# Three message blocks for each node group of a graph network, on one core: another tiling of the sums, of z and of y

## The chip, the core and the metric

The kernel runs on one core of one Trainium2 chip. The metric is device time in microseconds (us) of one execution, as the median of several. The engines are PE (TensorE, with its weight loads listed apart as PEld), DVE (VectorE), ACT (ScalarE), POOL (GpSimd) and SP (SyncE, which here only issues transfers). SP, ACT and POOL each have DMA queues of their own.

## What is computed

A graph of N = 50000 nodes with 128 features and E = 25000 edges, sorted by destination. Two convolutions, a residual and a norm, then an edge and a node MLP, a residual and a norm:

```python
def spline_conv(x, src, dst, u, W, root, bias):
    h = jnp.einsum('nd,kdo->kno', x, W)
    msg = (1.0 - u)[:, None] * h[0][src] + u[:, None] * h[1][src]
    agg = jax.ops.segment_sum(msg, dst, num_segments=n)      # divided by max(count, 1)
    return agg + x @ root + bias
x1 = spline_conv(x, src, dst, u, W1, root1, b1)
y  = layernorm(x + spline_conv(x1, src, dst, u, W2, root2, b2))
h  = relu(concat(y[src], edge_attr) @ W1a + b1a) @ W1b + b1b
agg = segment_sum(h, dst) / max(count, 1)
out = layernorm(y + relu(concat(y, agg, u_glob) @ W2a + b2a) @ W2b + b2b)
```

All data are float32. Products that must stay exact are made in one of two ways: as fp32 matmuls, which PE does in two passes (the profile counts each pass), or from a high and a low part in the rounded type fp32r, as hi·hi + lo·hi + hi·lo.

## The kernel before

The nodes lie in 98 groups of 512, the edges in 98 groups of 256. There are three passes, `first_phase`, `second_phase` and `third_phase`. Each is a software pipeline: `run_steps` calls one function `step(g, n)` per engine, with g the edge group of the step and n = g − LAG the node group (LAG 8 in the first two passes). The first 24 steps and the last ones are written out, those between are a loop of 8. Each engine runs its own list in the order of its own `step`, and semaphores hold the lists together. Nothing else sets the order.

**Edges.** POOL copies a group's source indices (`src_now`, L359) and gathers two tiles of rows with indirect transfers (L370). PE transposes them and multiplies them with the two weight matrices (L293 and L304 in pass 2; L293 and `split_product`, L257, in pass 1). ACT and DVE mix the halves with the weights 1−u and u over the count (L334, L346). SP stores the messages in edge order.

**Sums.** Since the edges are sorted, the messages of 128 nodes lie next to each other, nearly always in at most 128 rows. For a node group SP loads four windows of 128 message rows (`load_windows`), whose first rows were worked out in the prologue (`start_row`). DVE compares each row's destination with the node numbers (`make_onehot`, L454), and PE multiplies window by one-hot. In pass 1 a message row carries 1/count and its destination beside the 128 features; POOL reads both out of the window (`rel_all` L649, `inv_all` L651), and makes the windows' high part (L652), DVE their low part (L748). If a block held over 128 messages or the edges weren't sorted, a general path would run (passes without joined loops, and `sum_messages`); here the joined path runs.

**Pass 1** makes x1 (first convolution) and z = x + x1·root2 + what belongs to it. Per step PE does: four transposes of x (L662), the edge transposes, the root product in three fp32r passes, eight products of windows with one-hots (L677, L678), the edge products, four transposes of x1 (L688) and x1·root2 (L693). ACT copies the transposed x to `nodeT_hi` (L713), DVE makes `nodeT_lo` (L751), and adds x to the root2 product (L742).

**Pass 2** gathers x1, makes the messages of the second convolution, and adds in one PSUM bank the bias (L801), z by a product with the identity (L803), and the four windows' sums (L806). DVE and ACT do the norm (L487, L494, L503, L523). ACT's queue loads z and stores y, through a view that takes 512 B pieces (`tile_nodes`); the view `four_nodes` takes four consecutive rows, 2 KB, per partition.

**Pass 3** transposes attributes and gathered y rows, runs the edge MLP, sums its messages with a one-hot that carries 1/count (four `tensor_scalar`, L462, and L966 on PE), and runs the node MLP and the norm.

## Time and profile before

| | us |
|---|---|
| median of 3 runs | 1751.06 |
| fastest and slowest of them | 1748.01, 1755.45 |
| the profiled execution | 1747.66 |
| its span, first to last instruction | 1745.5 |

| engine | busy us | share of the span |
|---|---|---|
| PE | 1610.5 | 92% |
| PEld | 1454.5 | 83% |
| DVE | 1180.2 | 68% |
| ACT | 1030.9 | 59% |
| POOL | 894.8 | 51% |

The times come from the profile of one execution; what lies around the span (2.2 us here) is start and end. Shares over the whole span mix three passes with different limits, so the passes are looked at one by one. A busy time is that of an engine's records; records of PE overlap a little, so the distance between the starts of two groups of matmuls tells what they cost, not the sum of their durations.

### The profile page before, as it was taken

Reading aid. Unit: us, or ns where it says so; the run is one execution under the profiler, and the core shown is the slowest. Engines: PE = TensorE matmul, PEld = TensorE weight load, DVE = VectorE, ACT = ScalarE, POOL = GpSimd, SP = SyncE. Lnnn points to the kernel's source line nnn. Section 1 sums busy time; section 2 is a strip of 40 time slices with the busy share of each in tenths; the row PEclk is TensorE's granted clock in tenths of the full one; section 3 lists DMA queues with packets and bytes.
Section 4 is the critical chain, followed back from the end, with each engine's and each line's share of the span. In section 5 each row is a group of like instructions: output and inputs, shape, how many; then the busy total and the mean of one; then the engine's idle time right before and its main releaser. Section 6 shows DMA issues by size and latency. Waiting matters only on the chain. (4 is left out here: it accounts for less than half of the span.)

```text
span 1745.5 us, 45395 instructions
## 1 busy us (share of the span) xinstructions
PE 1610.5 (92%) x11379; PEld 1454.5 (83%) x11406; DVE 1180.2 (68%) x3980; ACT 1030.9 (59%) x2556; POOL 894.8 (51%) x1295
## 2 busy tenths in 40 slices
PE   2799999999959898998589999999999999999997
PEld 1699999999947676766389999999999999999986
DVE  3788888888727687878546666666666666666665
ACT  0466666666527676777545666666666666666655
POOL 4587777778368666663074443333333333333211
PEclk9899999999969999999899999999999999999999
DMA  2599999999859999999754444444444444444431
GB/s 74 140 305 296 310 309 309 307 305 312 288 163 279 293 292 292 311 305 291 210 173 126 139 134 141 135 137 135 135 135 135 135 135 135 135 136 138 129 114 61
DMA packets 422667, 350.59 MB, mean 201 GB/s; under 512 B 46544, under 2 KB 350354, under 8 KB 422578
## 3 DMA queue, kind: packets, MB, share of 16 engines
q1 hardware_dynamic: 268738, 206.70, 39.0%
q10 hardware_dynamic: 135024, 104.30, 18.4%
q0 software_dynamic: 18816, 38.57, 8.1%
q8 instruction: 35, 0.57, 0.1%
q14 instruction: 54, 0.44, 0.1%
HBM read 207.83 MB, written 141.56 MB: 200 GB/s over the span
## 5 line engine op out<-in xcount | busy, mean ns | idle before, releaser
L915 POOL TENSOR_TENSOR node_in<-node_in,b2b_bc 128x512 f32<-128x512 f32 x98 | 126.4, 1290 | 468.1 <-PE banks L946 468.0
L370 POOL DMA_INDIRECT erows<-x_tab,src_now x196 | 202.8, 1035 | 74.6 <-issue 45.2
L370 POOL DMA_INDIRECT erows<-in_x_dram,src_now x196 | 206.4, 1053 | 50.7 <-issue 45.2
L503 ACT ACTIVATE std<-mv,eps 128x4 f32<-128x4 f32 x196 | 58.1, 297 | 289.6 <-DVE mv L494 198.9
L370 POOL DMA_INDIRECT erows<-y_tab,src_now x196 | 199.6, 1018 | 47.1 <-issue 45.5
L334 ACT ACTIVATE part<-banks,omu_mean 128x128 f32<-128x128 f32 x392 | 122.5, 363 | 162.1 <-PE banks L304 104.6
L1065 DVE TENSOR_TENSOR aggT_lo<-banks,aggT_hi 128x512 fp32r<-128x512 f32 x98 | 67.8, 692 | 148.8 <-ACT aggT_hi L1025 148.8
L1049 DVE TENSOR_TENSOR edgeT_lo<-banks,edgeT_hi 128x512 fp32r<-128x512 f32 x98 | 67.8, 692 | 139.8 <-ACT edgeT_hi L1008 139.8
L523 ACT ACTIVATE done<-val,nmr,rstd 128x128 f32<-128x128 f32 x392 | 161.0, 491 | 0.0
L346 DVE SCALAR_TENSOR_TENSOR mess<-banks,u_mean,part 128x128 f32<-128x128 f32 x392 | 118.8, 344 | 56.2 <-ACT part L334 55.2
L994 PE MATMUL banks<-w2b,node_hid 128*128 128x128 f32 x784 | 151.4, 275 | 1.0 <-DVE val L1061 1.0
L995 PE MATMUL banks<-w2b,node_hid 128*128 128x128 f32 x784 | 151.6, 275 | 0.0
L523 ACT ACTIVATE done<-banks,nmr,rstd 128x128 f32<-128x128 f32 x392 | 148.0, 475 | 0.1
L806 PEld LDWEIGHTS banks<-window,onehot 128*128 128x128 f32 x784 | 105.4, 196 | 48.0 <-issue 48.0
L994 PEld LDWEIGHTS banks<-w2b,node_hid 128*128 128x128 f32 x784 | 126.2, 191 | 9.9 <-ACT node_hid L1033 1.1
L1033 ACT ACTIVATE node_hid<-banks,c_col 128x512 f32<-128x512 f32 x196 | 123.0, 679 | 5.1 <-PE banks L257 5.1
L293 PE MATMUL banks<-ident,erows 128*128 128x128 f32 x392 | 79.1, 285 | 48.3 <-issue 21.9
L995 PEld LDWEIGHTS banks<-w2b,node_hid 128*128 128x128 f32 x784 | 119.0, 192 | 0.0
L257 PE MATMUL banks<-edgeT_hi,w1a_hi 128*128 128x256 f32 x392 | 118.4, 302 | 0.5 <-ACT edge_hid L1021 0.5
L720 ACT ACTIVATE x1T<-banks,b_col 128x512 f32<-128x512 f32 x98 | 67.5, 688 | 87.1 <-PE banks L678 86.0
L462 DVE TENSOR_SCALAR onehot<-node_iota_u,rel_all,inv_all 128x128 f32<-128x128 f32 x392 | 114.7, 356 | 4.0 <-issue 3.9
L359 POOL COPY src_now<-src_all 128x2 int32 (+1 forms) x297 | 58.8, 199 | 112.5 <-DMA y_tab<-done 57.4
(185 smaller groups left out, 5004.8 us busy)
## 6 DMA issues: line engine op xcount, KB each, us to landing
window<-messages SPq DMA_DIRECT2D x784, 64.0 KB
window<-messages SPq DMA_DIRECT2D x392, 65.0 KB
node_in<-in_x_dram SPq DMA_DIRECT2D x98, 256.0 KB, 4.2
x_tab<-val ACTq DMA_DIRECT2D x98, 256.0 KB
z_tab<-done ACTq DMA_DIRECT2D x98, 256.0 KB
node_in<-z_tab ACTq DMA_DIRECT2D x98, 256.0 KB
y_tab<-done ACTq DMA_DIRECT2D x98, 256.0 KB
node_in<-y_tab SPq DMA_DIRECT2D x98, 256.0 KB, 2.6
```

The costliest lines, as they stand in the source:

```text
L257: mm = pe.matmul(h, w, xx, start=(first and k == 0), stop=(last and k == len(passes) - 1))
L293: mm = pe.transpose(bank[0][:, v * P:(v + 1) * P], erows[:, g.slot(8), v, :], ident[:, :])
L334: a = act.activation(part0[:, g.slot(2), v, :], bank[1 + g.slot(2)][:, v * 2 * D:v * 2 * D + D], ACT.Copy, scale=at_group(weights, g)[:, v ...
L346: d = dve.scalar_tensor_tensor(out=self.buffer[:, g.slot(4), v, 0:D], in0=bank[1 + g.slot(2)][:, v * 2 * D + D:(v + 1) * 2 * D], scalar=at ...
L370: pool.indirect_dma_start(erows[:, g.slot(8), v, :], None, table, IndirectOffsetOnAxis(ap=src_now[:, g.slot(8), v:v + 1], axis=0), bounds_ ...
L462: d = dve.tensor_scalar(onehot[:, n.slot(2), t, :], iota[:, :], rel_all[:, bass.ds(n.number * U + t, 1)], inv_all[:, bass.ds(n.number * U ...
L523: a = act.activation(done[:, k, t, :], self.values[k][:, t, :], ACT.Identity, bias=nmr[:, k, t:t + 1], scale=rstd[:, k, t:t + 1])
L806: mm = pe.matmul(tiles(sums)[:, t, :], onehot[:, n.slot(2), t, :], window[:, n.slot(4), t, :], start=False, stop=(t == U - 1))
L915: pool.tensor_tensor(node_in[:, n.slot(8), :, :], node_in[:, n.slot(8), :, :], b2b_bc[:, :].unsqueeze(1).to_broadcast([P, U, D]), ALU.add) ...
L994: pe.matmul(tiles(bank[7])[:, u, :], node_hid[:, n2.slot(2), 0, u * P:(u + 1) * P], w2b[:, 0, :], start=True, stop=False)
L995: mm = pe.matmul(tiles(bank[7])[:, u, :], node_hid[:, n2.slot(2), 1, u * P:(u + 1) * P], w2b[:, 1, :], start=False, stop=True)
L1033: act.activation(node_hid[:, n1.slot(2), m, :], bank[5 + m][:, :], ACT.Relu, bias=c2_col[:, m:m + 1]).then_inc(s_hr, 1)
```

## The change

All three passes cut a node group's 512 nodes into three blocks of 176, 168 and 168, not four of 128: three windows of 128 message rows, three starts, and one-hots of 176 (or 168) columns. What goes with it:

- *Message rows* of pass 1 carry the destination only. 1/count lies per edge in `inv_all`; in pass 3 the messages are scaled at the edge (POOL makes `b1b_mean`, DVE scales while it adds the bias).
- *Pass 1*: ACT copies the transposed x as fp32 to `xT`; POOL casts `nodeT_hi` from it, behind `rel_all` and the high windows (384 columns, not 512). DVE's one-hot (528 columns), low windows and `nodeT_lo` wait for that cast. x1·root2 is made transposed, as one fp32 product of 512 columns, and z is added from `xT`, written in node order.
- *Pass 2*: LAG 10. Windows are loaded one step earlier and ahead of the message store on SP. z comes by four transposes in place of the product with the identity. A block's 176 nodes reach over two tiles of 128 nodes, so the one-hot has 768 columns and there are six products. z and y are stored and loaded in 2 KB pieces, in tables padded to 98 × 512 rows.
- *Pass 3*: the sums go over high and low windows in fp32r (six products of 176 columns) with a one-hot in one operation; POOL makes the high windows, DVE the low ones. `out` is stored in 512 B pieces. The gather of y takes indices recomputed for the order in which y now lies (`rows_of_y`, on DVE at step 4 of pass 1).

The core of the diff:

```diff
-INV = D
-DEST = D + 1
-ROW = D + 2
+DEST = D
+ROW = D + 1
+WIDTHS = (176, 168, 168)
+OFFSETS = (0, 176, 344)
+W = len(WIDTHS)
...
+        def high_windows(pool, n, buffer, joined):
+            count = windows(joined)[0]
+            return pool.tensor_copy(window_hi[:, n.slot(2), 0:count, :], buffer[:, n.slot(4), 0:count, 0:D])
+        def low_windows(dve, n, buffer, joined):
+            count = windows(joined)[0]
+            return dve.tensor_tensor(window_lo[:, n.slot(2), 0:count, :], buffer[:, n.slot(4), 0:count, 0:D],
+                                     window_hi[:, n.slot(2), 0:count, :], ALU.subtract)
...
@@ first_phase, gpsimd @@
+                        pool.wait_ge(s_xT, n.done(1))
...
-                        pool.tensor_copy(inv_all[:, bass.ds(n.number * U, U)], window1[:, n.slot(4), :, INV])
-                        pool.tensor_copy(window_hi[:, n.slot(2), :, :], window1[:, n.slot(4), :, 0:D]).then_inc(s_dr, 1)
+                        high_windows(pool, n, window1, edges and nodes)
+                        pool.tensor_copy(nodeT_hi[:, n.slot(2), :], xT[:, n.slot(4), :]).then_inc(s_hi, 1)
...
@@ first_phase, tensor @@
-                        for t in range(U):
-                            pe.matmul(spread(sums, t), window_hi[:, n1.slot(2), t, :], onehot_r[:, n1.slot(2), t, :], start=False, stop=False)
+                        for t in range(count):
+                            at, nq = offsets[t] // U, widths[t] // U
+                            for part in (window_hi, window_lo):
+                                mm = pe.matmul(columns[:, :, at:at + nq], part[:, n1.slot(2), t, :], hot[:, t, :, 0:nq],
...
-                        for u in range(U):
-                            mm = pe.matmul(tiles(bank[7])[:, u, :], x1T[:, n2.slot(2), u * P:(u + 1) * P], r2[:, :], start=True, stop=True)
+                        pe.matmul(bank[7][:, :], r2[:, :], x1T[:, n2.slot(2), :], start=True, stop=True).then_inc(s_r2, 1)
...
@@ second_phase @@
-            LAG = 8
+            LAG = 10
+                    load_windows(sp, n.back(-3), messages[1], window, s_win, s_ag, e.s_put if joined else None)
                     e.store(sp, g.back(3))
-                    load_windows(sp, n.back(-2), messages[1], window, s_win, s_ag, e.s_put if joined else None)
...
-                        pe.matmul(sums[:, :], ident[:, :], node_in[:, n.slot(8), :, :].rearrange("p u f -> p (u f)"),
-                                  start=False, stop=False)
+                        for u in range(U):
+                            pe.matmul(tiles(sums)[:, u, :], node_in[:, n.slot(8), u, :], ident[:, :], start=False, stop=False, is_transpose=True)
+                        pairs = [(t, u, 2 * t + u - t) for t in range(W) for u in (t, t + 1)] if joined else [(t, t, t) for t in range(U)]
...
-                    load_nodes(act, n.back(-3), z_tab, tile_nodes, s_x, s_ag)
-                    store_nodes(act, n.back(4), y_tab, tile_nodes, done, norm.s_y, s_put)
+                    load_nodes(act, n.back(-3), z_tab, four_nodes, s_x, s_ag, placed=True)
+                    store_nodes(act, n.back(4), y_tab, four_nodes, done, norm.s_y, s_put, placed=True)
...
@@ third_phase @@
-                    store_nodes(sp, n.back(5), out, four_nodes, done, norm.s_y, s_put)
+                    store_nodes(sp, n.back(5), out, tile_nodes, done, norm.s_y, s_put)
...
-                        make_weighted_onehot(dve, n, node_iota_u, s_oh, s_ag)
+                        dve.wait_ge(s_wh, n.done(1))
+                        low_windows(dve, n, window, joined).then_inc(s_wl, 1)
...
+        def rows_of_y(dve):
```

How the instructions stand, at three places. First POOL in the steady loop of pass 1, before (`erows` are the gathered rows, `aggT_hi` is the memory that the high windows share):

```order
L649 ISA [waits nodes1_windows_loaded3,nodes1_root_and_means]
L649 TENSOR_TENSOR rel_all<-window,starts 128x4
L651 REGISTER_ALU
L651 COPY inv_all<-window 128x4
L652 CAST aggT_hi<-window 128x512
L359 ISA [waits conv1_rows_transposed]
L359 COPY src_now<-src_all 128x2
L370 DMA erows<-in_x_dram,src_now 128x128 [waits conv1_sources_ready,conv1_rows_transposed,conv1_rows_gathered2]
L370 DMA erows<-in_x_dram,src_now 128x128
```

The same place after (`node_hid` is the memory that holds `xT` in pass 1):

```order
L681 ISA [waits nodes1_windows_loaded3,nodes1_xT_copied,nodes1_root_and_means]
L681 TENSOR_TENSOR rel_all<-window_rows,starts 128x3
L557 CAST window_hi<-window_rows 128x384
L684 CAST nodeT_hi<-node_hid 128x512
L381 ISA [waits conv1_rows_transposed]
L381 COPY src_now<-src_all 128x2
L392 DMA erows<-in_x_dram,src_now 128x128 [waits conv1_sources_ready,conv1_rows_transposed,conv1_rows_gathered2]
L392 DMA erows<-in_x_dram,src_now 128x128
```

The cast of `nodeT_hi` came from ACT to POOL, in front of the copy of the source indices, and the whole list of a step now waits for ACT's copy of the transposed x.

DVE in the same loop, before:

```order
L325 TENSOR_TENSOR edgeT_hi<-banks,edgeT_hi 128x256 [waits conv1_rowsT_copied,conv1_products]
L454 TENSOR_TENSOR edgeT_lo<-node_iota_u,rel_all 128x512 [waits nodes1_root_and_means,nodes1_ends_ready]
L748 TENSOR_TENSOR aggT_lo<-window,aggT_hi 128x512
L751 TENSOR_TENSOR nodeT_lo<-banks,nodeT_hi 128x512 [waits nodes1_xT_high_ready]
L742 TENSOR_TENSOR done<-banks,node_in 128x512 [waits nodes1_root2_product,nodes1_z_stored2]
```

And after:

```order
L347 TENSOR_TENSOR edgeT_hi<-banks,edgeT_hi 128x256 [waits conv1_rowsT_copied]
L783 REGISTER_ALU
L489 ISA [waits nodes1_root_and_means,nodes1_xT_high_ready]
L489 TENSOR_TENSOR onehot_r<-node_iota_u,rel_all 128x528
L561 TENSOR_TENSOR window_lo<-window_rows,window_hi 128x384
L786 TENSOR_TENSOR nodeT_lo<-node_hid,nodeT_hi 128x512
L776 TENSOR_TENSOR done<-banks,node_hid 128x4x128 [waits nodes1_root2_product,nodes1_z_stored1]
```

The wait for the high part of x stands in front of the one-hot now, and `nodeT_lo` reads two tiles of SBUF where it read PSUM.

PE in the loop of pass 2, before (`b_rows` is the bias, `node_in` holds z):

```order
L293 MATMUL banks<-ident,erows 128x128 [waits conv2_rows_gathered2,conv2_rowsT_copied]
L293 MATMUL banks<-ident,erows 128x128
L801 MATMUL banks<-b_rows,ones 128x512 [waits nodes2_normed,nodes2_onehot_ready,nodes2_windows_loaded2]
L803 MATMUL banks<-node_in,ident 128x512 [waits nodes2_z_loaded2]
L806 MATMUL banks<-window,onehot 128x128 x4
L304 MATMUL banks<-w,rowsT 128x256 [waits conv2_messages_ready,conv2_rowsT_copied]
L304 MATMUL banks<-w,rowsT 128x256
```

And after:

```order
L315 MATMUL banks<-ident,erows 128x128 [waits conv2_rows_gathered0,conv2_rowsT_copied]
L315 MATMUL banks<-ident,erows 128x128
L836 MATMUL banks<-b_rows,ones 128x512 [waits nodes2_normed,nodes2_onehot_ready,nodes2_windows_loaded2]
L839 MATMUL banks<-ident,node_in 128x128 [waits nodes2_z_loaded2]
L839 MATMUL banks<-ident,node_in 128x128 x3
L843 MATMUL banks<-window_rows,onehot 128x128 x6
L326 MATMUL banks<-w,rowsT 128x256 [waits conv2_messages_ready,conv2_rowsT_copied]
L326 MATMUL banks<-w,rowsT 128x256
```

The order is as it was; one product of 512 columns became four transposes, and four products became six. An fp32 product is two passes on PE in both; a transpose is one.

## Rows read from the trace of the kernel before

**Rows 1.** Busy time of each engine in a steady stretch of each pass.

```profile
core 0: us, PE busy (x) PEld busy (x) DVE busy (x) ACT busy (x) POOL busy (x), PEclk, DMA share, GB/s
200.00:400.00 200.00, 200.00 (x1635) 193.92 (x1634) 163.21 (x374) 124.35 (x282) 153.84 (x282) 1.00 0.97 307
560.00:840.00 280.00, 251.10 (x1327) 188.69 (x1348) 217.28 (x1035) 196.19 (x635) 167.03 (x221) 0.99 1.00 296
1000.00:1700.00 700.00, 698.09 (x5137) 652.33 (x5136) 446.02 (x1544) 424.33 (x967) 266.25 (x304) 1.00 0.44 135
```

**Rows 2.** Timeline of PE, pass 1: start, us, engine, line, out<-in, shape, count.

```profile
299.90 0.60 PE L662 MATMUL banks<-ident,node_in 128*128 128x128 f32 x4
...
301.25 0.22 PE L677 MATMUL banks<-edgeT_lo,aggT_hi 128*128 128x128 f32 x1
...
302.09 0.45 PE L257 MATMUL banks<-w_hi,edgeT_hi 128*128 128x256 f32 x2
...
303.29 1.06 PE L693 MATMUL banks<-r,x1T 128*128 128x128 f32 x8
304.19 0.60 PE L662 MATMUL banks<-ident,node_in 128*128 128x128 f32 x4
304.62 0.38 PE L293 MATMUL banks<-ident,erows 128*128 128x128 f32 x2
```

**Rows 3.** Timelines of ACT, POOL and DVE, same steps; brackets: idle before, releaser.

```profile
300.60 0.60 ACT L713 ACTIVATE nodeT_hi<-banks 128x512 fp32r<-128x512 f32 x1 [0.23 <-PE banks L662]
...
303.43 0.21 POOL L649 TENSOR_TENSOR rel_all<-window,starts 128x4 f32 x1
...
303.70 0.60 POOL L652 CAST aggT_hi<-window 128x512 fp32r<-128x512 f32 x1
304.25 0.17 POOL L359 COPY src_now<-src_all 128x2 int32 x1
...
307.62 0.19 POOL L649 TENSOR_TENSOR rel_all<-window,starts 128x4 f32 x1 [0.69 <-DMA window<-messages]
...
301.85 0.68 DVE L454 TENSOR_TENSOR edgeT_lo<-node_iota_u,rel_all 128x512 fp32r<-128x512 f32 x1
```

**Rows 4.** Timeline of PE, pass 2, and the record of line L803.

```profile
699.98 1.03 PE L304 MATMUL banks<-w,rowsT 128*128 128x256 f32 x4
...
701.28 1.02 PE L803 MATMUL banks<-node_in,ident 128*128 128x512 f32 x2
702.13 1.05 PE L806 MATMUL banks<-window,onehot 128*128 128x128 f32 x8
703.03 1.03 PE L304 MATMUL banks<-w,rowsT 128*128 128x256 f32 x4
...
L803 PE MATMUL banks<-node_in,ident x196: 590/592/1061, 519.4 to 858.6; 128*128 128x512 f32 x196
```

**Rows 5.** Timeline of DVE, pass 2.

```profile
702.83 0.69 DVE L454 TENSOR_TENSOR onehot<-node_iota,rel_all 128x512 f32<-128x512 f32 x1
...
705.02 0.61 DVE L346 SCALAR_TENSOR_TENSOR mess<-banks,u_mean,part 128x128 f32<-128x128 f32 x2 [0.17 <-ACT part L334]
...
705.88 0.69 DVE L454 TENSOR_TENSOR onehot<-node_iota,rel_all 128x512 f32<-128x512 f32 x1
```

**Rows 6.** ACT's DMA queue, 200 to 400 us, then 600 to 800: packets, MB, share.

```profile
q10 hardware_dynamic: 13479, 24.56, 33.0%
...
q10 hardware_dynamic: 60266, 29.93, 51.1%
```

**Rows 7.** Timeline of PE, pass 3.

```profile
1304.51 1.05 PE L966 MATMUL banks<-onehot,window 128*128 128x128 f32 x8
1305.40 0.39 PE L974 MATMUL banks<-w1b,edge_hid 128*128 128x128 f32 x2
```

**Rows 8.** Timelines of POOL and DVE, start of pass 2.

```profile
515.64 0.72 POOL L359 COPY src_now<-src_all 128x2 int32<-128x2 int32 x1
...
515.64 0.68 DVE L454 TENSOR_TENSOR onehot<-node_iota,rel_all 128x512 f32<-128x512 f32 x1
```

**Rows 9.** Timeline of DVE, start of pass 1.

```profile
51.80 0.36 DVE L1302 TENSOR_TENSOR u_mean<-u_all,banks 128x196 f32<-128x196 f32 x1 [1.52 <-PE banks L1312]
```

More of the change, by code:

```diff
@@ L674, in step @@
                                       last=False)
-                        pe.wait_ge(s_oh, n1.done(1))
-                        for t in range(U):
-                            pe.matmul(spread(sums, t), window_hi[:, n1.slot(2), t, :], onehot_r[:, n1.slot(2), t, :], start=False, stop=False)
-                            mm = pe.matmul(spread(sums, t), window_lo[:, n1.slot(2), t, :], onehot_r[:, n1.slot(2), t, :],
-                                           start=False, stop=(t == U - 1))
+                        count, offsets, widths = windows(edges and nodes)
+                        columns = sums[:, :].rearrange("o (u q) -> o u q", u=U)
+                        hot = onehot_r[:, n1.slot(2), 0:count * widths[0]].rearrange("p (t u q) -> p t u q", t=count, u=U)
+                        for t in range(count):
+                            at, nq = offsets[t] // U, widths[t] // U
+                            for part in (window_hi, window_lo):
+                                mm = pe.matmul(columns[:, :, at:at + nq], part[:, n1.slot(2), t, :], hot[:, t, :, 0:nq],
+                                               start=False, stop=(t == count - 1 and part is window_lo))
                         mm.then_inc(s_ag, 1)
@@ L912, in step @@
                     if n.real():
+                        if n.follows(2):
+                            pool.wait_ge(s_ag, n.back(2).done(1))
+                        pool.wait_ge(s_win[n.slot(4)], n.landed(16 * windows(edges and nodes)[0], 4))
+                    if edges and nodes and g.real():
+                        if g.follows(4):
+                            pool.wait_ge(s_ms, g.back(4).done(1))
+                        pool.tensor_tensor(b1b_mean[:, g.slot(4), :, :], b1b_bc[:, :].unsqueeze(1).to_broadcast([P, V, D]),
+                                           at_group(inv_all, g).unsqueeze(2).to_broadcast([P, V, D]), ALU.mult).then_inc(s_bm, 1)
+                    if n.real():
+                        if edges:
+                            high_windows(pool, n, window, True).then_inc(s_wh, 1)
                         pool.wait_ge(s_T, n.done(1))
@@ L916, in step @@
                                            b2b_bc[:, :].unsqueeze(1).to_broadcast([P, U, D]), ALU.add).then_inc(s_xb, 1)
+                        if not edges:
+                            high_windows(pool, n, window, False).then_inc(s_wh, 1)
                 if edges and nodes:
@@ L1117, in _ @@
                 sp.wait_ge(s_pad, 2)
[L1118 removed]
+                for m in messages:
                     sp.dma_start(m[E:E + P, :], pad_rows[:, 0:m.shape[1]]).then_inc(s_padst, 16)
```

321 lines of the change are left out of this document (187 added, 134 removed).

## The prediction

> **What bounds the kernel now.** I first cut the span by what PE does: a prologue to about 44 us, pass 1 to 490, pass 2 to 866, pass 3 to the end, each pass a software pipeline of 98 edge groups and 98 node groups. The table of stages [rows 1] then says who is busy in the steady part of each. In pass 1 PE is busy all 200 of 200 us, and the DMA engines 0.97 of it: both are near their end. In pass 2 PE falls to 251 of 280 while the DMA share is 1.00: DMA sets the pace. In pass 3 PE has 698 of 700 at a DMA share of 0.44: PE alone. The granted clock is 0.99 to 1.00 in all three, the 2.4 GHz level.
>
> The second view is PE's timeline inside a step. In pass 1 the four node transposes start at 299.90 and again at 304.19, a step of 4.29 us [rows 2]. The DMA work in it is 0.97 × 4.29 = 4.16 us. POOL has its work done in 3.50 us per step: 4.19 from one `rel_all` to the next, less the 0.69 it waited for a window [rows 3]. In pass 2 PE's stretch without a wait, from one L304 to the next, is 3.05 us, but L803 has 196 instructions (98 groups) over 339.2 us, 3.50 per group [rows 4], so 0.45 per group is a wait. DVE there needs 3.05 less 0.17 of waiting = 2.88 [rows 5].
>
> **Pass 1, PE.** The eight message products run from 301.25 to 302.09, 0.84 us; six remain. Per product that is 0.105, and the six products of 256 columns that follow take 303.29 − 302.09 less the four x1 transposes (0.43, as the four at 304.19 to 304.62) = 0.77, or 0.13 each, so 176 columns lie between 0.105 and 0.13 [rows 2]. Six cost 0.63 to 0.77; I take 0.63, since weight loading and not columns looks like the limit (PEld 193.92 of 200 [rows 1]). Gain 0.07 to 0.21, taken 0.21. The root2 product, eight instructions in 0.90 [rows 2], becomes one of 512 columns; the same form in pass 2, L803, takes 0.85 [rows 4]. Gain 0.05. PE's floor: 4.03.
>
> **Pass 1, the others.** One window less out of four takes 65 KB from DMA, of 307 GB/s × 4.29 us = 1317 KB per step [rows 1], in small packets, which is worth at least 4.16 × 65/1317 = 0.2: DMA 3.96 or less. POOL loses the `inv_all` copy (0.27 for that and `rel_all`, of which half) and a quarter of the 0.55 cast, and gains the cast of `nodeT_hi`, 0.55: 3.50 − 0.14 − 0.14 + 0.55 = 3.77 [rows 3]. A longer chain arises: transposes, ACT's copy to `xT` (starts 0.70 after the transposes, 0.60 long), POOL's `rel_all`, high windows (0.40) and `nodeT_hi` (0.60), then three DVE operations (0.62, 0.45, 0.68), then PE's root product in the next step. That is 0.70 + 0.60 + 0.14 + 0.40 + 0.60 + 0.62 + 0.45 + 0.68 = 4.19, with about 0.2 for hand-overs 4.4; the root product stands some 0.6 into the next step, so the step can't be under 3.8. Four limits (3.77, 3.8, 3.96, 4.03) so close together rarely give exactly the largest; I take 4.08, between 4.03 and the old 4.29. Over the 90 steps with both kinds of group: 90 × 0.21 = 18.9 gained. In the last eight steps no edge work covers the chain. A step there was 4.29 less edge products (0.77) and edge transposes (about 0.2) = 3.3; with the chain it is about 3.95: 8 × 0.6 = 5 lost. `rows_of_y` adds seven DVE operations at step 4, by the 128x196 operation's 0.36 [rows 9] 2.5 us (0 to 3.5). POOL's new constants in the prologue: 1 (0 to 3), since gathers stand behind them. Pass 1: −18.9 + 5 + 2.5 + 1 = **−10.4**.
>
> **Pass 2.** PE: z by four transposes of 128 columns, 0.43, for 0.85; twelve product passes at 0.90/8 = 0.1125, 1.35, for 0.90 [rows 2, 4]. 3.05 − 0.42 + 0.45 = 3.08. DVE: the one-hot grows from 512 to 768 columns; 512 take 0.69, so 256 more cost 0.27 to 0.35 [rows 5]: 2.88 + 0.3 = 3.18, at most 3.05 + 0.35 = 3.40. DMA: the queue of z and y takes 51.1% of a 3.50 group, 1.79 us; in pass 1 the same queue stores x1 and z, as many bytes per group (29.93 and 24.56 MB in 200 us are 0.52 MB in both), in 2 KB pieces, at 33.0% of a 4.29 step: 1.42 [rows 6]. So pieces of 2 KB save 0.37, and one window of the six equal shares of q1 saves 0.2: 3.50 − 0.57 = 2.9, up to 3.1 if the gather's read order costs something. DMA stops being the bound; DVE and PE, at 3.18 and 3.08, take over. I take 3.25 (3.08 to 3.50). 87 groups × 3.25 and the last 10, without edges, at about 2.8 make 311 against 339: −28. LAG 10 for 8 adds two edge-only steps of 2.65: +5.3. Loading windows one step earlier, ahead of the message store on SP, puts that store behind the window's wait for stores two groups on; these lie a step back, so I cost it at nothing, with the lengthened LAG as its cover. Pass 2: **−23**.
>
> **Pass 3.** Eight product passes from 1304.51 to 1305.40, 0.89 [rows 7], become six at 0.11: 0.67 (0.63 to 0.77 as above). 98 × 0.22 = −21.6. The new work, POOL's two and DVE's low windows, lies beside a PE that is busy throughout: DVE is busy 446 of 700, POOL 266 [rows 1]. Stores of `out` in 512 B pieces go to a DMA that is at 0.44; they cost only the last store, 0.3 (0 to 1). Pass 3: **−21.3**.
>
> **Sum.** 1747.66 (the profiled run; its span is 1745.5 and 2.2 lies around it, unchanged) − 10.4 − 23 − 21.3 = 1693. The median of the runs stands 3.4 above the profiled one: **1696**.
>
> **A rule weighed: the shared port.** Row first: where POOL's `src_now` copy and a DVE operation with two SBUF inputs both start at 515.64, the copy takes 0.72 and not the 0.17 at 304.25 [rows 3, 8]. The Trainium skill, SBUF — State Buffer, section "SBUF: two separate sides", says that a DVE operation with two SBUF inputs and a GpSimd operation that reads SBUF take one port pair as an exclusive lock; the trace agrees by 0.72. It speaks against this change, since the changed pass 1 lets DVE start three such operations at the very signal behind which POOL's next copy stands.
>
> **Rivals.** *POOL is locked out* (0.10): the copy waits out the first DVE operation, POOL's step is 3.77 + 0.55 = 4.3, and pass 1 gains nothing: 1696 + 90 × 0.24 = 1718. For it: the equal start above. Against: the copy begins 0.55 after the cast begins, before the cast's 0.60 are over [rows 3], so it should come first. *The same lock, whole train* (the slower side, 0.04): the copy waits 1.75 for all three DVE operations, POOL's step is 5.5 and pass 1 takes 90 × 1.42 = 128 more: 1824. It decides where POOL's step is over 4.8, that is where the copy waits over 1.0. Against: 0.72 is one operation's length, not two.
>
> *DVE takes DMA's place in pass 2* (0.13): with the wide one-hot and hand-overs to PE a group stays at 3.50, and LAG still costs 5: 1696 + 22 + a little for the tail = 1722. For it: DVE's 3.05 now has only 0.17 of slack. Against: 2.88 + 0.3 is well under 3.50.
>
> *The 176 columns cost more* (0.03): if a product takes 0.14 instead of 0.105, six cost as much as eight: 1696 + 19 + 22 = 1737. Against: 0.13 for 256 columns. *Everything at its floor* (0.08): pass 1 at 4.03 and pass 2 at 3.08 give 1696 − 4.5 − 15 = 1676.
>
> *The clock falls* (0.01): pass 2 does six transposes of its step's PE work. At the 1.2 GHz level the 3.08 would double: 98 × 3 = +290, 1986. Against: pass 1 does ten in 4.29 at a granted 1.00 [rows 1, 2]. The Trainium skill, TensorE: Matmul & The Clock Gate, Part 4, "PE-mode transpose", says that transposes don't count as busy for the clock; no row here shows a fall from them.
>
> *The change doesn't take effect*: if a block held over 128 messages, the general path would run, and be far slower. By the inputs the largest block of 176 or 168 nodes holds 114, so no chance is set aside.
>
> **Chances.** Forecast, 1680 to 1714: 0.58. Floor 0.08, locked POOL 0.10, DVE in pass 2 0.13, columns 0.03, several shortfalls together that leave it near 1751 0.03, the train 0.04, the clock 0.01. 0.5% is 8.8 us, about what a measurement of this kernel can tell from no change: 1742.3 and 1759.8. Faster 0.58 + 0.08 + 0.10 + 0.13 + 0.03 = 0.92, same 0.03, slower 0.05. The range reaches down to the floors, 1676, and up past 1722 to 1726; out of it stay 0.11 and part of the floor.
>
> **What would show it.** In the changed profile: pass 1's transposes 4.08 apart, POOL's copy at 0.17 to 0.2; pass 2 at 3.25 per group with the DMA share under 0.95 and PE's wait naming DVE or ACT; pass 3's six products in 0.67. A `src_now` copy of 0.7 in pass 1, a DMA share of 1.00 in pass 2, or six products over 0.75 would make the forecast wrong.

## The result, and the profile after

The changed kernel takes 1724.93 us (median of four runs, 1720.13 to 1726.72) against 1751.22 for the kernel before: the ratio is 0.9844, with a 95% interval of 0.9815 to 0.9873. It is faster by 26.3 us; the forecast was 55. The profiled execution took 1720.13, its span is 1717.9.

The table of stages of the changed kernel, with the columns of [rows 1], shows which passes moved:

```profile
200.00:400.00 200.00, 195.69 (x1248) 156.64 (x1247) 172.97 (x370) 122.83 (x278) 174.26 (x278) 1.00 0.94 288
560.00:840.00 280.00, 258.21 (x1891) 234.31 (x1921) 248.97 (x1100) 208.78 (x669) 191.90 (x225) 1.00 0.95 295
1000.00:1700.00 700.00, 693.53 (x5064) 646.30 (x5062) 479.06 (x1504) 436.14 (x992) 353.82 (x463) 1.00 0.44 127
```

In pass 1 PE is no longer busy all the time (195.69 of 200) and POOL has gone from 154 to 174. In pass 2 PE is busier (258 of 280) and the DMA share is 0.95. The granted clock is 1.00 in all three stretches.

To cut the span into stages I take the first and the last start of one PE line per pass: the x transposes of pass 1, the z product or z transposes of pass 2, the sums of pass 3. The records, first of before (L662, L966; L803 is in [rows 4]), then of after (L694, L839, L1023):

```profile
L662 PE MATMUL banks<-ident,node_in x392: 272/273/473, 66.8 to 479.0; 128*128 128x128 f32 x196
...
L966 PE MATMUL banks<-onehot,window x784: 270/275/348, 902.7 to 1723.9; 128*128 128x128 f32 x196
```

```profile
L694 PE MATMUL banks<-ident,node_in x392: 271/273/372, 68.4 to 480.8; 128*128 128x128 f32 x196
...
L839 PE MATMUL banks<-ident,node_in x392: 270/273/421, 528.1 to 845.1; 128*128 128x128 f32 x196
...
L1023 PE MATMUL banks<-onehot_r,window_hi x294: 241/270/352, 894.7 to 1695.3; 128*128 128x168 f32 x98, 128*128 128x176 f32 x49
```

| stage | before | after | difference | forecast |
|---|---|---|---|---|
| start to the last x transposes of pass 1 | 479.0 | 480.8 | +1.8 | −10.4 |
| from there to the first z of pass 2 | 40.4 | 47.3 | +6.9 | +5.3 |
| first to last z of pass 2 (97 groups) | 339.2 | 317.0 | −22.2 | −28.4 |
| last z to the first sums of pass 3 | 44.1 | 49.6 | +5.5 | 0 |
| first to last sums of pass 3 (97 groups) | 821.2 | 800.6 | −20.6 | −21.6 |
| last sums to the end | 21.6 | 22.6 | +1.0 | +0.3 |
| span | 1745.5 | 1717.9 | −27.6 | −54.8 |

Of the 27 us that are missing, 12 lie in pass 1, which gained nothing, 6 in the steady part of pass 2, 5.5 at the start of pass 3, and 3 in small things.

What holds pass 1 is read from POOL's timeline in one step of the changed kernel:

```profile
301.98 0.20 POOL L681 TENSOR_TENSOR rel_all<-window_rows,starts 128x3 f32 x1
302.12 0.51 POOL L557 CAST window_hi<-window_rows 128x384 fp32r<-128x384 f32 x1
302.57 0.60 POOL L684 CAST nodeT_hi<-node_hid 128x512 fp32r<-128x512 f32 x1
303.13 0.17 POOL L381 COPY src_now<-src_all 128x2 int32 x1
303.46 1.48 POOL L392 DMA_INDIRECT erows<-in_x_dram,src_now  x1 [0.16 <-issue]
305.25 1.01 POOL L392 DMA_INDIRECT erows<-in_x_dram,src_now  x1 [0.30 <-issue]
306.29 0.20 POOL L681 TENSOR_TENSOR rel_all<-window_rows,starts 128x3 f32 x1
```

From one `rel_all` to the next it is 4.31, with no wait but the issue gaps of 0.16 and 0.30. The list that I had at 3.77 is full at 4.31, and DVE waits for it. The `src_now` copy takes its short 0.17. The gather behind it takes 1.48 where it took 1.05; the second one 1.01. The two gathers of a step before:

```profile
302.26 1.14 POOL L370 DMA_INDIRECT erows<-in_x_dram,src_now  x1 [0.30 <-issue]
...
304.58 1.05 POOL L370 DMA_INDIRECT erows<-in_x_dram,src_now  x1 [0.15 <-issue]
```

DVE's operations at the time of the long gather:

```profile
303.32 0.71 DVE L489 TENSOR_TENSOR onehot_r<-node_iota_u,rel_all 128x528 fp32r<-128x528 f32 x1 [1.30 <-POOL nodeT_hi L684]
303.94 0.55 DVE L561 TENSOR_TENSOR window_lo<-window_rows,window_hi 128x384 fp32r<-128x384 f32 x1
304.41 0.69 DVE L786 TENSOR_TENSOR nodeT_lo<-node_hid,nodeT_hi 128x512 fp32r<-128x512 f32 x1
305.01 1.09 DVE L776 TENSOR_TENSOR done<-banks,node_hid 128x512 f32<-128x512 f32 x1
```

The long gather begins 0.14 into the first of three operations with two SBUF inputs, with 0.48 of it left (the next begins at 303.94), and takes 0.43 more than it took; the short one begins under the z addition, which reads PSUM. It is the rest of that one operation that the gather waits out, not the train of three. In the timelines from 110 to 440 us, 86 gathers of the changed kernel begin while DVE runs such an operation, and take 1.40 in the mean; 68 others take 0.99 to 1.05, also the 8 inside which such an operation begins. The kernel before has the same: 15 gathers that begin under such an operation take 1.12 to 1.51 (the 1.14 above is one), the other 139 take 0.99 to 1.06. The change releases DVE's one-hot just ahead of a step's first gather: 68 of 76 first gathers begin under it. The z addition has grown too, from 0.69 to 1.09; it now writes every fourth word.

### The profile page after: what moved, and what is told of

It is laid out like the page before. It is cut to its first block and busy times, and to the rows that moved or that the text cites. A ratio compares the mean times of both kernels' runs of the same rounds, so it can differ in the third digit from the quotient of the medians.

```text
span 1717.9 us, 43969 instructions
## 1 busy us (share of the span) xinstructions
PE 1578.7 (92%) x10972; PEld 1401.6 (82%) x11008; DVE 1246.1 (73%) x3889; ACT 1033.8 (60%) x2556; POOL 1068.6 (62%) x1502
## 5 line engine op out<-in xcount | busy, mean ns | idle before, releaser
L966 POOL TENSOR_TENSOR node_in<-node_in,b2b_bc 128x512 f32<-128x512 f32 x98 | 127.3, 1299 | 342.8 <-PE banks L1000 342.8
L392 POOL DMA_INDIRECT erows<-in_x_dram,src_now x196 | 234.7, 1198 | 47.7 <-issue 45.2
L392 POOL DMA_INDIRECT erows<-x_tab,src_now x196 | 218.7, 1116 | 54.2 <-issue 41.0
L368 DVE SCALAR_TENSOR_TENSOR mess_rows<-banks,u_mean,part 128x128 f32<-128x128 f32 x392 | 118.7, 359 | 42.0 <-ACT part L356 37.5
L843 PE MATMUL banks<-window_rows,onehot 128*128 128x128 f32 x1176 | 148.2, 276 | 0.0
L843 PEld LDWEIGHTS banks<-window_rows,onehot 128*128 128x128 f32 x1176 | 140.0, 193 | 0.0
L561 DVE TENSOR_TENSOR window_lo<-window_rows,window_hi 128x384 fp32r<-128x384 f32 x196 | 113.4, 578 | 5.6 <-POOL window_hi L557 5.6
```

The costliest lines, as they stand in the source:

```text
L368: d = dve.scalar_tensor_tensor(out=self.buffer[:, g.slot(4), v, 0:D], in0=bank[1 + g.slot(2)][:, v * 2 * D + D:(v + 1) * 2 * D], scalar=at ...
L392: pool.indirect_dma_start(erows[:, g.slot(8), v, :], None, table, IndirectOffsetOnAxis(ap=src_now[:, g.slot(8), v:v + 1], axis=0), bounds_ ...
L561: return dve.tensor_tensor(window_lo[:, n.slot(2), 0:count, :], buffer[:, n.slot(4), 0:count, 0:D], window_hi[:, n.slot(2), 0:count, :], A ...
L843: mm = pe.matmul(tiles(sums)[:, u, :], onehot[:, n.slot(2), k * P:(k + 1) * P], window[:, n.slot(4), t, :], start=False, stop=((t, u, k) = ...
L966: pool.tensor_tensor(node_in[:, n.slot(8), :, :], node_in[:, n.slot(8), :, :], b2b_bc[:, :].unsqueeze(1).to_broadcast([P, U, D]), ALU.add) ...
```

## The experiments

All times are medians, next to the changed kernel's 1724.9; the ratio is to runs of the kernel before on the same chip. High part of x by ACT, the same with POOL kept busy, bias means and pass 2's old schedule ran on one chip; z read in steps, first bias means, narrow one-hot and small pieces on a second; the last four rows on a third. The narrow one-hot leaves out the third block's own columns, and the two kernels with small pieces and the kernel before with 2 KB pieces leave z and y in another order; these four serve for their time alone.

| kernel | us | ratio, 95% interval |
|---|---|---|
| changed kernel | 1724.9 | 0.9844, 0.9815 to 0.9873 |
| high part of x by ACT | 1708.6 | 0.9741, 0.9693 to 0.9788 |
| the same, POOL kept busy | 1721.1 | 0.9812, 0.9760 to 0.9863 |
| the first, z read in steps | 1703.7 | 0.9720, 0.9679 to 0.9760 |
| bias means by ACT | 1741.8 | 0.9924, 0.9900 to 0.9949 |
| first bias means by ACT | 1716.5 | 0.9792, 0.9751 to 0.9833 |
| pass 2's old schedule | 1723.2 | 0.9826, 0.9776 to 0.9877 |
| narrow one-hot in pass 2 | 1723.6 | 0.9827, 0.9785 to 0.9869 |
| small pieces in pass 2 | 1714.4 | 0.9789, 0.9745 to 0.9833 |
| small pieces, old schedule | 1713.9 | 0.9789, 0.9764 to 0.9815 |
| fourth window in pass 2 | 1743.8 | 0.9942, 0.9915 to 0.9969 |
| kernel before, 2 KB pieces | 1762.3 | 1.0065, 1.0042 to 1.0089 |
| combined | 1683.5 | 0.9620, 0.9593 to 0.9646 |

**Pass 1: whose list is it?** The theory was POOL's list; the rivals were DMA or DVE, and the longer chain through ACT, POOL and DVE. In the first of two kernels, ACT makes `nodeT_hi` from PSUM beside `xT`, and DVE's one-hot waits for the high windows alone:

```diff
-                        pool.wait_ge(s_xT, n.done(1))
...
-                        pool.tensor_copy(nodeT_hi[:, n.slot(2), :], xT[:, n.slot(4), :]).then_inc(s_hi, 1)
...
+                        act.activation(nodeT_hi[:, n.slot(2), :], bank[3][:, :], ACT.Copy).then_inc(s_hi, 1)
...
-                        dve.wait_ge(s_hi, n.done(1))
+                        dve.wait_ge(s_wh, n.done(1))
...
```

> The changed kernel, with nodeT_hi of pass 1 made by ACT from PSUM again (beside xT), so that POOL has no cast of it and no wait for xT. Theory (POOL's own list sets pass 1's step: 0.14 + 0.45 + 0.56 + 0.33 + 1.48 + 0.30 + 1.00 = 4.3 us in the changed kernel): POOL falls to about 3.75, PE takes over at 4.03 to 4.1, the distance of the x transposes falls from 4.3 to about 4.08 and the time by 90 x 0.22 = 20, to about 1705. Rival (DMA, at 0.94, or DVE, with its longer z addition, sets the step): the step stays at 4.25 or more and the time within 5 us of 1725.

In the second, POOL casts constants for just as long, and DVE's one-hot waits for that cast:

```diff
+                        pool.tensor_copy(aggT_lo[:, n.slot(2), :], two_tiles_iota[:, 0:2, :].rearrange("p t q -> p (t q)")).then_inc(s_wh, 1)
...
```

> As the kernel with nodeT_hi by ACT, but POOL casts 512 columns of a constant into a tile that nobody reads, at the place where it cast nodeT_hi, and DVE waits for that as before. POOL's list keeps its length, only its wait for ACT's copy of x is gone. Theory (POOL's list is the bound): the step stays at 4.3 and the time at 1720 to 1726. Rival (the chain transposes, ACT, POOL, DVE, PE is the bound, not POOL's length): the step falls to 4.1 and the time to about 1705, as without the cast.

The x transposes of the one, then of the other:

```profile
L694 PE MATMUL banks<-ident,node_in x392: 272/273/421, 68.3 to 465.7; 128*128 128x128 f32 x196
```

```profile
L695 PE MATMUL banks<-ident,node_in x392: 272/273/421, 68.4 to 478.1; 128*128 128x128 f32 x196
```

Pass 1 takes 397.4 in the first (4.10 per step) against 412.4 in the changed kernel (4.25), and 409.7 with POOL busy. The whole time follows: 1708.6 and 1721.1, on one chip, and no run of the one is as long as any of the other. So of the 15 us the wait for ACT's copy is worth 2.7, about 2 of them in the last seven steps. The second kernel keeps POOL's length and also DVE's wait for POOL, so it doesn't tell these two apart; POOL's own waits do. Of the 200 us from 200 to 400 in the changed kernel it waits 21.3 for the issue of its gathers, and 3.2 for all else together. Its list is full.

In the first kernel, too, POOL's list isn't the 3.75 that I expected. Its row, and two places of POOL with DVE beside them:

```profile
200.00:400.00 200.00, 198.50 (x1301) 162.86 (x1299) 191.84 (x385) 151.12 (x336) 175.22 (x242) 1.00 0.98 300
```

```profile
296.29 0.51 POOL L381 COPY src_now<-src_all 128x2 int32 x1
...
299.60 1.33 POOL L681 TENSOR_TENSOR rel_all<-window_rows,starts 128x3 f32 x1
```

```profile
295.69 1.07 DVE L561 TENSOR_TENSOR window_lo<-window_rows,window_hi 128x384 fp32r<-128x384 f32 x1
...
299.11 0.69 DVE L489 TENSOR_TENSOR onehot_r<-node_iota_u,rel_all 128x528 fp32r<-128x528 f32 x1
299.72 0.55 DVE L561 TENSOR_TENSOR window_lo<-window_rows,window_hi 128x384 fp32r<-128x384 f32 x1
300.19 0.68 DVE L791 TENSOR_TENSOR nodeT_lo<-node_hid,nodeT_hi 128x512 fp32r<-128x512 f32 x1
```

POOL is busy 175 of 200, as in the changed kernel (174). Only 14 of 154 gathers begin under DVE's train now, but the copy takes 0.51 for 0.17, and `rel_all`, begun under the one-hot, takes 1.33 for 0.20 and ends behind the last of the three. So the step is near the one that I had forecast from PE in part by luck. I had 4.08 for the steps with edges and 3.95 for the last eight, a mean of 4.07; 4.10 came. By the starts of the x transposes, the steps with edges take 4.15 and the last seven 3.3. About half of the steps with edges do stand at PE's 4.03; what makes the others longer isn't shown.

**The z addition.** DVE is busy 192 of 200 us in the kernel with the high part by ACT, so I had it walk in the order of its output:

```diff
-                        dve.tensor_tensor(in_order(z[:, n3.slot(4), :, :]), tiles(bank[7]),
-                                          xT[:, n3.slot(4), :].rearrange("p (u j) -> p u j", u=U), ALU.add).then_inc(s_z, 1)
+                        as_z = lambda t: t.rearrange("p (u t j) -> p t j u", u=U, t=U)
+                        dve.tensor_tensor(z[:, n3.slot(4), :, :].rearrange("p t (j u) -> p t j u", u=U), as_z(bank[7][:, :]),
+                                          as_z(xT[:, n3.slot(4), :]), ALU.add).then_inc(s_z, 1)
```

> The kernel with nodeT_hi by ACT (1708.6), and DVE's z addition walked in the order of its output, so that it writes SBUF in sequence and reads PSUM and xT in steps; it takes 1.09 with the other order where it took 0.69 before the change. Theory (the scattered write costs the 0.4, and DVE at 192 of 200 busy is next to bind in pass 1 once POOL is relieved): the operation falls to about 0.7, the step from 4.10 to 4.03 and the time by 3 to 7. Rival (a scattered read costs as much, or PE holds 4.10): 1.09 stays, or the time stays within 2.

Groups of DVE operations between 200 and 400 us, in the kernel before, then without and with this edit (busy, mean ns, idle before):

```profile
L742 DVE TENSOR_TENSOR done<-banks,node_in 128x512 f32<-128x512 f32 x47 | 32.5, 691 | 34.4 <-PE banks L693 34.4
```

```profile
L779 DVE TENSOR_TENSOR done<-banks,node_hid 128x512 f32<-128x512 f32 x48 | 52.0, 1083 | 2.4 <-PE banks L727 2.4
```

```profile
L780 DVE TENSOR_TENSOR done<-banks,node_hid 128x512 f32<-128x512 f32 x49 | 52.6, 1073 | 3.3 <-PE banks L727 2.8
```

The operation isn't shorter: 1.07 for 1.08. Reading in steps (here of 128 words) costs as much as writing in steps of four. The time is 5.0 lower all the same, of which pass 1 has 2.6 (394.8 for 397.4); the two ran on different chips and the intervals overlap, so I don't count that as shown.

**The start of pass 3.** PE waits 3.8 us for the first low windows there, and POOL's steps, from one `b1b_mean` to the next, are 3.28 long (timelines of PE and of POOL, changed kernel):

```profile
894.75 0.35 PE L1023 MATMUL banks<-onehot_r,window_hi 128*128 128x176 f32 x1 [3.79 <-DVE window_lo L561]
```

```profile
888.70 0.62 POOL L959 TENSOR_TENSOR b1b_mean<-b1b_bc,inv_all 128x256 f32<-128x256 f32 x1
...
891.98 0.63 POOL L959 TENSOR_TENSOR b1b_mean<-b1b_bc,inv_all 128x256 f32<-128x256 f32 x1
```

Before the first sums a step has edge work only, which takes PE 2.7 us. POOL's two gathers fit in that; with `b1b_mean` they don't. I moved it to ACT:

```diff
-                        pool.tensor_tensor(b1b_mean[:, g.slot(4), :, :], b1b_bc[:, :].unsqueeze(1).to_broadcast([P, V, D]),
-                                           at_group(inv_all, g).unsqueeze(2).to_broadcast([P, V, D]), ALU.mult).then_inc(s_bm, 1)
...
+                        for v in range(V):
+                            a = act.activation(b1b_mean[:, g.slot(4), v, :], b1b_bc[:, :], ACT.Copy, scale=at_group(inv_all, g)[:, v:v + 1])
+                        a.then_inc(s_bm, 1)
```

> The changed kernel, with b1b_mean of pass 3 made by ACT (two activations of 128 columns with a scale) and not by POOL. Theory (in the edge-only steps at the start of pass 3 POOL's list of 3.29 us per step is longer than PE's 2.7, and the first sums come 6.4 us later after the first gathered rows than in the kernel before): these steps go back to 2.7, the time falls by 4 to 6, to about 1720, all of it before the first sums of pass 3. Rival (POOL's delay there is hidden, or ACT's extra 0.7 per step costs in the steady part, where ACT is busy 436 of 700): no change, or slower by up to 10.

The theory came true for the stretch and not for the time; the rival has the direction, but neither its size (17 us slower, and not up to 10) nor its reason. From the last z to the first sums it is 43.9, not 49.6. But the 97 groups behind take 826.7, not 800.6. What got longer shows on DVE. Its group of `window_lo` from 1000 to 1600 us (busy, mean ns, idle before), in the changed kernel and then with the means on ACT, and one such place in the timelines of POOL and DVE of the second:

```profile
L561 DVE TENSOR_TENSOR window_lo<-window_rows,window_hi 128x384 fp32r<-128x384 f32 x71 | 39.2, 552 | 0.0
```

```profile
L561 DVE TENSOR_TENSOR window_lo<-window_rows,window_hi 128x384 fp32r<-128x384 f32 x69 | 66.8, 968 | 0.0
```

```profile
1318.86 1.34 POOL L962 TENSOR_TENSOR node_in<-node_in,b2b_bc 128x512 f32<-128x512 f32 x1 [3.76 <-PE banks L996]
1318.96 1.66 DVE L561 TENSOR_TENSOR window_lo<-window_rows,window_hi 128x384 fp32r<-128x384 f32 x1
```

With `b1b_mean` gone from POOL's list, its bias addition begins 0.1 ahead of DVE's `window_lo`, which then takes 1.66 for 0.55: of the 69, the 26 that begin under the bias addition take 1.66 in the mean, the other 43 take 0.55. PE's products and weight loads wait for it before the sums, 58.9 us in 75 waits together, against 22.2 in 13 in the changed kernel. So the change of place went wrong by a collision: here DVE is the one that waits. Then only the first five groups on ACT, those of the edge-only steps:

```diff
+                    if joined and g.real() and not n.real():
...
+                        for v in range(V):
+                            a = act.activation(b1b_mean[:, g.slot(4), v, :], b1b_bc[:, :], ACT.Copy, scale=at_group(inv_all, g)[:, v:v + 1])
+                        a.then_inc(s_ba, 1)
```

> The changed kernel, with b1b_mean made by ACT for the first five edge groups of pass 3 alone (those of the edge-only steps), by POOL for the others. In the run with all of them on ACT the stretch from the first gathered rows to the first sums was 30.3 and not 36.1, but the steps behind it went from 8.25 to 8.52. Theory (POOL bounds the edge-only steps alone): this stretch is about 30.5, the steps stay at 8.25, the time falls by 4 to 6, to about 1719.5. Rival (the delay comes back in the first steps with sums, since POOL is then behind): within 2 of the changed kernel.

The stretch is 44.5 (49.6 in the changed kernel, 44.1 before), the steps stay at 8.27 (8.25), and the time falls to 1716.5. The fall of the median, 8.4, is more than this stretch explains, and the intervals of the ratios overlap; the profiled executions differ by 3.2 only. The 5.1 in the stretch is what the profile shows.

**Pass 2: what brought the groups from 3.50 to 3.27?** Six kernels. A measure of the noise first: the five kernels above leave pass 2 as it is in the changed kernel, and its 97 groups take 317.8 to 321.9 in their profiles, against 317.0; from the last x transposes to the first z it is 45.1 to 47.0, against 47.3. First DVE, whose one-hot I had as the next bound:

```diff
...
-                        make_onehot(dve, n, two_tiles_iota[:, :, :] if joined else every_window(node_iota[:, :], U), s_ag, onehot,
+                        make_onehot(dve, n, two_tiles_iota[:, 0:2, :] if joined else every_window(node_iota[:, :], U), s_ag, onehot,
```

> The changed kernel with pass 2's one-hot made for two blocks only (512 columns, as before), and the third block multiplied with the columns of the first: the sums of pass 2 are left wrong so as to see what DVE's 256 extra columns cost. Theory (after the change pass 2's groups, at 3.27, stand on DVE and PE at 3.1 to 3.2 with the DMA share at 0.95): DVE loses 0.3 per group and PE's 3.08 or DMA's 3.1 take over, the groups go to 3.1 to 3.2 and the time falls by 7 to 15. Rival (DMA or POOL's gathers hold the groups at 3.27): within 4 of the changed kernel.

DVE's busy time from 560 to 840 falls from 249 to 228, and the groups stay: 318.9. DVE doesn't bind. Then the schedule, which the change had moved together with the windows:

```diff
-            LAG = 10
+            LAG = 8
...
-                    load_windows(sp, n.back(-3), messages[1], window, s_win, s_ag, e.s_put if joined else None)
                     e.store(sp, g.back(3))
+                    load_windows(sp, n.back(-2), messages[1], window, s_win, s_ag, e.s_put if joined else None)
```

> The changed kernel with pass 2's schedule of before: LAG 8, messages stored ahead of the windows, windows loaded two groups ahead. Theory (two edge-only steps of 2.65 are what LAG 10 costs, and the transfers have room now): 3 to 6 us faster than the changed kernel, about 1720, with pass 2 still at 3.27 to 3.3 per group. Rival (the early windows carry the gain of pass 2): the groups go to 3.4 or more and the time is 6 us or more above 1725.

From the last x transposes to the last z it is 365.7 against 364.3: the start is 3.7 shorter, the groups take 322.1 for 317.0. The start, 43.6, is shorter than in any of those six; the groups aren't clear of the noise. The old schedule makes no difference that these runs can tell, and neither theory holds. Then the pieces:

```diff
-                    load_nodes(act, n.back(-3), z_tab, four_nodes, s_x, s_ag, placed=True)
-                    store_nodes(act, n.back(4), y_tab, four_nodes, done, norm.s_y, s_put, placed=True)
+                    load_nodes(act, n.back(-3), z_tab, tile_nodes, s_x, s_ag, placed=True)
+                    store_nodes(act, n.back(4), y_tab, tile_nodes, done, norm.s_y, s_put, placed=True)
```

> The changed kernel with z loaded and y stored in pieces of 512 B in pass 2 as before the change; z and y then stand in the wrong order, so the output isn't the reference's. Theory (2 KB pieces are what freed the DMA engines in pass 2, 0.37 of 3.50 us per group): the groups go back to 3.45 to 3.55, the DMA share to 1.00, the time up by 18 to 26, to about 1747. Rival (the window left out, one of four, did most of it): the groups stay under 3.35 and the time rises by less than 8.

This is the run that overturned my account of pass 2. With 512 B pieces it isn't 20 us slower but 10 faster. The intervals overlap a little, but its four times (1711.9 to 1718.6) all lie under those of the narrow one-hot on the same chip (1719.6 to 1724.7), and its groups take 305.0, clear of the noise. ACT's DMA queue from 600 to 800 us, in the changed kernel and then with small pieces:

```profile
q10 hardware_dynamic: 17128, 31.18, 45.4%
```

```profile
q10 hardware_dynamic: 66029, 32.79, 55.2%
```

PE's longest waits from 560 to 820 us (us in total, times, longest), in the same order:

```profile
PE banks L836 <- DMA window_rows<-messages: 6.8, 13, 1.0
PE banks L839 <- DMA window_rows<-messages: 5.6, 7, 1.3
```

```profile
PE banks L836 <- DVE onehot L489: 4.0, 10, 0.8
```

The small pieces do show a greater share (55.2% for 45.4%), as [rows 6] had led me to think. But the groups take 3.14 and not 3.27, and PE's waits for windows are gone (12.4 us in the changed kernel). So the packets' time isn't a cost that the windows pay. That the windows stand behind long packets of the other queue would fit, but isn't shown. The Trainium skill, DMA: Bandwidth & Descriptors, section "Specifications", puts the least transfer for line rate at 512 B; the runs agree that pieces of 2 KB bring no speed (3.14 at 512 B, 3.27 at 2 KB). The same with the old schedule:

> The changed kernel with 512 B pieces in pass 2 (z and y in the wrong order, 1714.4 in that form) and pass 2's schedule of before (LAG 8, stores first, windows two groups ahead). Theory (the early windows no longer matter once small pieces let windows through): the groups stay at 3.14 to 3.18 and the two edge-only steps are saved, 1709 to 1712. Rival (the early windows and LAG 10 are what brought pass 2 from 3.50 down): the groups go to 3.3 or more, 1720 or more.

1713.9, as with the new schedule: the groups take 10.6 more in all (3.25 each), and the start is 7.7 shorter (40.7 for 48.4). Here the early windows do shorten the groups, and LAG 10 takes most of it back; again neither theory holds. The opposite edit, 2 KB pieces in the kernel before:

```diff
-                    load_nodes(act, n.back(-3), z_tab, tile_nodes, s_x, s_ag)
-                    store_nodes(act, n.back(4), y_tab, tile_nodes, done, norm.s_y, s_put)
+                    load_nodes(act, n.back(-3), z_tab, four_nodes, s_x, s_ag)
+                    store_nodes(act, n.back(4), y_tab, four_nodes, done, norm.s_y, s_put)
```

> The kernel before with z loaded and y stored in 2 KB pieces in pass 2 and nothing else changed; z and y then stand in the wrong order, so the output isn't the reference's. Theory of the prediction (pieces of 512 B cost 0.37 us of DMA work per group and DMA is the bound): the groups go from 3.50 to 3.15 to 3.3, the time falls by 20 or more. Rival (after the run with small pieces: the size of the pieces does not pay, long pieces hold the windows back): no gain, 3.50 to 3.65, the time the same or up to 15 longer.

The record of its z product:

```profile
L803 PE MATMUL banks<-node_in,ident x196: 590/592/1061, 524.8 to 871.5; 128*128 128x512 f32 x196
```

346.7 for 97 groups, 3.57 where [rows 4] had 3.50, and the whole is slower, 1.0065. So the 2 KB pieces cost in both kernels; how much is less sure here, since pass 1, which the edit leaves alone, is 4.6 longer in this profile too. Last the window that the change leaves out, put back:

```diff
+                    if table is messages[1]:
+                        sp.dma_start(buffer[:, n.slot(4), W, :], table[bass.ds(at, P), :]).then_inc(s_win[n.slot(4)], 16)
...
-                        pe.wait_ge(s_win[n.slot(4)], n.landed(16 * windows(joined)[0], 4))
+                        pe.wait_ge(s_win[n.slot(4)], n.landed(16 * U, 4))
```

> The changed kernel with a fourth window loaded in pass 2, a copy of the third that nobody reads but PE waits for. Theory (the window left out is what freed DMA in pass 2): the groups go from 3.27 back to 3.45 or more, the time up by 18 or more. Rival (it is the schedule or PE's other products): up by less than 8.

Its z transposes, and PE's longest wait from 560 to 820:

```profile
L841 PE MATMUL banks<-ident,node_in x392: 270/273/421, 527.5 to 869.0; 128*128 128x128 f32 x196
```

```profile
PE banks L838 <- DMA window_rows<-messages: 24.7, 31, 2.3
```

The groups go back to 3.52 and the time up by 19. One window of 64 KB is worth 0.25 us per group, as much as the whole gain of pass 2; what else the change did there adds up to about nothing, with the 2 KB pieces on the side of the losses. The stretch from 560 to 820 us of the kernel before, the changed kernel, the one with small pieces and the one with the fourth window:

```profile
560.00:820.00 260.00, 233.92 (x1236) 175.66 (x1256) 202.56 (x962) 183.27 (x593) 167.03 (x221) 0.99 1.01 299
560.00:820.00 260.00, 243.79 (x1779) 221.34 (x1807) 232.33 (x1024) 194.73 (x629) 191.90 (x225) 1.00 0.95 295
560.00:820.00 260.00, 251.91 (x1848) 229.95 (x1877) 239.87 (x1069) 203.54 (x655) 205.06 (x227) 1.00 1.06 308
560.00:820.00 260.00, 233.32 (x1674) 206.42 (x1674) 215.35 (x947) 179.90 (x583) 181.03 (x223) 0.99 0.96 295
```

The share goes from 0.95 to 1.06, the rate only from 295 to 308 GB/s. By the rate of 295, a window's 65.5 KB are 0.22 us, an estimate near the 0.25: pass 2 goes about at the pace of its bytes. What sets the rate isn't shown.

**Combined.** All that helped, with z and y in the right order (z in two transfers of every second row, y stored by tiles):

> All that helped, in one kernel: nodeT_hi by ACT, z addition in output order, b1b_mean by ACT for the first five groups of pass 3, and 512 B pieces in pass 2, here with z and y in the right order (z in two transfers of every second row, y stored by tiles, so that the gather's indices need only the last group's shift). If the gains add: 1703.7 - 8.4 (first biases) - 10.5 (small pieces) = 1685, within 4. Rival (in pass 2 ACT's second issue, or in pass 3 the y loads in 512 B pieces, take back what the pieces give): 1693 or more.

1683.5, a ratio of 0.962 to the kernel before and 41 us under the changed kernel: the gains add (1685 was expected). It is the best of all kernels here.

## Why the prediction was wrong, point by point

- **What bounds the kernel**: right for passes 1 and 3. For pass 2 "DMA sets the pace" was right in effect, since a window more or less moved the groups by 0.25; but the share of the DMA engines doesn't tell it (from 560 to 820 us 1.01 at 3.50, 0.95 at 3.27, and 1.06 at 3.14 with small pieces).
- **Pass 1, PE**: right. Six products run from 301.05 to 301.69, 0.64; with the high part by ACT about half of the steps with edges stand at 4.03, the floor that I gave.
- **Pass 1, the others**: the step that failed. "3.50 − 0.14 − 0.14 + 0.55 = 3.77" took the gathers over at their old 1.05. The first one takes 1.48, since it now begins under DVE's one-hot and waits for its end. 3.77 + 0.43 = 4.20, and the list stands at 4.31; that the step would have come near the floor without the 0.43 is by this sum, since no run takes the collision alone away. It is the rival *POOL is locked out* (1718) that came, at 0.10, by another member of the list: not the copy, which is as short as I said, but the gather behind it. Of the 12 missing in pass 1, the steps with edges lost more (they stay at 4.29, where 4.08 was forecast), and the last eight gave some back: I set 5 us aside for the chain there, and the last seven steps lost 1.3 (3.67 each for 3.49).
- **The shared port**: the rule named there was right, and I applied it to one instruction where it held for each that POOL starts under such an operation of DVE's: the gather (1.48), and with the high part by ACT the copy (0.51) and `rel_all` (1.33). The trace of the kernel before had it already, in the gathers of 1.12 to 1.51. The Trainium skill, SBUF — State Buffer, section "SBUF: two separate sides", also says that GpSimd can't write the descriptors of its transfers while DVE runs an operation in a 2-port perf mode. The trace agrees in kind, 1.48 against 1.01 in the same step, though the operations here are of the other sort that the section names for the lock, with two SBUF inputs.
- **Pass 2**: 3.25 was forecast and 3.27 came, in part by luck, for reasons that were half wrong. The window's saving (0.2 forecast, 0.25 measured) was right. The 0.37 from 2 KB pieces was wrong in sign: they cost 0.08 in the kernel before and 0.12 in the changed one. DVE as the next bound was wrong: PE still waits for windows. The 6 us that are missing lie mostly in the groups with edges: the last edge transposes start at 815.8, so 87 groups take 288 us, 3.31 each, for 3.25; the last ten take 29 for 28.
- **LAG 10**: of the +6.9 ahead of pass 2's first z, 3.7 go with the old schedule (with a noise of 2) and 3.2 stay, unexplained; 5.3 was forecast. That the early windows buy something back in the groups was not counted: with 2 KB pieces the 5.1 isn't clear of the noise, with small pieces it is 10.6.
- **Pass 3**: −20.6 for −21.6 in the steady part. The cover that I named for POOL's `b1b_mean`, "a PE that is busy throughout", isn't there in the first steps: +5.5.
- **The sum**: the gain is half of the forecast, and the time lies inside the range's upper end by a us only (1726): the range was drawn from each rival alone, while two of the smaller misses came together with one rival.

## What to carry to other kernels

When an operation is moved to another engine, write out that engine's whole list for a step, gathers included, at the durations they have beside what will now run next to them, and do the same for the first steps of a pass, where the usual cover is missing. A busy share of the DMA engines says neither that they bound a stage nor what a change of packet size is worth; take one transfer away or put one back, and see what the waiting engine names. An experiment that relieves an engine and one that relieves it but keeps it busy tell its list from the wait for what feeds it; whether the list is full is read from the engine's own waits, and a busy time may hide waits for another engine.

## What the runs showed that I had not expected

- A DVE operation with two SBUF inputs and a POOL operation that reads SBUF hold each other up in both directions, and what counts is which of them began first: POOL's gather 1.48 for 1.05 when it begins under DVE's operation, 1.04 when DVE's begins inside it; DVE's 384 columns 1.66 for 0.55 under POOL's addition.
- An addition of 512 columns that reads PSUM and SBUF takes 1.08 when its output goes in steps of four words, 1.07 when its inputs go in steps of 128, 0.69 in sequence.
- Pieces of 512 B moved z and y at a greater share of the DMA engines' time than pieces of 2 KB, and the stage was shorter with them, 3.14 against 3.27 us per group.
